# Six PSUM banks for the feed-forward tiles, and attention one second-layer tile later

### What does this kernel compute?

```python
def attn(x):                        # x is layernorm(x) here
    V = x @ wv.T + bv
    pos = x @ w3d.T + b3d           # three coordinates a token
    scores = causal(-pairwise_l2(pos) * scale)
    return (softmax(scores) @ V) @ wo.T + bo

def ffn(x):                         # x is layernorm(x) here
    h = concatenate([x, -x], axis=-1)
    h = relu(s0 * (h @ sign(k0))) * 2        # 512 -> 1024
    h = relu(s1 * (h @ sign(k1))) * 2        # 1024 -> 1024
    return s2 * (h @ sign(k2))               # 1024 -> 256

x = x + attn(layernorm(x))
x = x + ffn(layernorm(x))
```

### What was edited?

The feed-forward tiles rotate through six PSUM banks instead of three; the three banks of position coordinates, which only the work ahead of the loop uses, become the last three of the six. Because of this sharing the first pass of the loop is written out, with a wait before its fourth first-layer tile. On TensorE, attention tiles 0 and 1 come after six second-layer tiles and tiles 2 and 3 after seven, and the transposes of the normalised result go behind the first half of layer three, right ahead of the value products. VectorE's and ScalarE's lists are reordered: on VectorE the normalisation for batch n+2 (`normalize1_t`) goes ahead of the low half of tile 6, its low half (`xn1_lo`) and `normalize2` stand ahead of the low half of tile 7, and `finish(n, 0)` goes ahead of `h_lo`.

```diff
-FBANKS = 3
+FBANKS = 6
...
-        fbank = [psum(f"fbank{i}", [P, 512]) for i in range(FBANKS)]
-        coord_bank = [psum(f"coord_bank{c}", [P, SEQ]) for c in range(COORDS)]
+        fbank = [psum(f"fbank{i}", [P, SEQ]) for i in range(FBANKS)]
+        coord_bank = fbank[FBANKS - COORDS:]
...
# ScalarE
-                for m in range(3, 7):
+                for m in range(3, 6):
                     relu_hi(n, NF + m)
                 if ahead:
                     xn1_hi(n + 2)
+                relu_hi(n, NF + 6)
                 relu_hi(n, NF + 7)
                 if attention:
                     h_hi(n + 1)
...
# VectorE
                 relu_lo(n, NF + 4)
+                relu_lo(n, NF + 5)
                 if attention:
                     for t in range(2):
                         softmax_factor(n + 1, t)
                         residual(n + 1, t)
                         ln2_stats(n + 1, t)
-                relu_lo(n, NF + 5)
+                if ahead:
+                    normalize1_t(n + 2)
+                relu_lo(n, NF + 6)
                 if attention:
                     for t in range(2, NT):
                         softmax_factor(n + 1, t)
...
                     ln2_var(n + 1)
                 if ahead:
-                    normalize1_t(n + 2)
-                relu_lo(n, NF + 6)
+                    xn1_lo(n + 2)
                 if attention:
                     normalize2(n + 1)
-                if ahead:
-                    xn1_lo(n + 2)
                 relu_lo(n, NF + 7)
+                finish(n, 0)
                 if attention:
                     h_lo(n + 1)
-                finish(n, 0)
...
# TensorE
-            def body(n, attention, ahead):
+            def body(n, attention, ahead, first=False):
                 for m in range(NF):
+                    if first and m == FBANKS - COORDS:
+                        pe.wait_ge(v_done, 2 * NT)
+                        pe.wait_ge(pos_done, 2 * NT)
                     layer0(n, m)
-                for m in range(0, 5):
+                for m in range(0, 6):
                     layer1(n, m)
                 if attention:
                     attend(n + 1, 0)
                     attend(n + 1, 1)
-                layer1(n, 5)
+                layer1(n, 6)
                 if attention:
                     attend(n + 1, 2)
                     attend(n + 1, 3)
-                layer1(n, 6)
                 layer1(n, 7)
+                layer2(n, 0)
                 if attention:
                     pe.wait_ge(x1_done, n * NT + 2 * NT)
                     turn_xn2(n + 1)
-                layer2(n, 0)
                 if ahead:
                     pe.wait_ge(h_done, n * ND + 2 * ND)
                     values(n + 2, 0)
```

More of the change, by code:

```diff
@@ L1285, in body @@
                 layer2(n, 1, [1], None if attention else coord_bank[0])
-            with pe.Fori(0, BATCHES - 2) as n:
+            body(0, True, True, True)
+            with pe.Fori(1, BATCHES - 2) as n:
                 body(n, True, True)
```

### What does the profiler show before the change?

How to read it: one execution, slowest core, us unless ns; L and a number is a source line. 1 busy time by engine, 2 the same in 40 slices (tenths; PEclk the granted TensorE clock), 3 DMA queues, 4 the chain that set the end, 5 groups by cost and what they waited for, 6 DMA issues and landing times.

```text
span 453.9 us, 7095 instructions
## 1 busy us (share of the span) xinstructions
PE 418.7 (92%) x2408; PEld 237.2 (52%) x2408; DVE 283.7 (63%) x664; ACT 217.3 (48%) x374; POOL 100.2 (22%) x120
## 2 busy tenths in 40 slices
PE   5757996999989998999989999799989999899997
PEld 3334542575446743575435844466435844474445
DVE  5899855666568475666666574876667555845122
ACT  2355578035943288034942279134962289114210
POOL 3778004200061004210061001510061002200000
PEclk9879999899999999899989999999999999999999
DMA  4704130113411062123411043113410040001001
GB/s 137 224 0 138 49 129 35 48 71 93 139 46 46 24 185 46 46 68 94 139 46 46 24 144 87 46 46 81 125 35 15 24 139 1 1 21 74 1 0 48
DMA packets 28255, 31.33 MB, mean 69 GB/s; under 512 B 9544, under 2 KB 24016, under 8 KB 28240
## 3 DMA queue, kind: packets, MB, share of 16 engines
q1 hardware_dynamic: 28080, 31.14, 22.4%
q10 hardware_dynamic: 160, 0.01, 0.0%
HBM read 22.68 MB, written 4.26 MB: 59 GB/s over the span
## 4 chain that ended last, share of the span: by engine, by line
PE 52%; ACT 18%; DVE 11%; DMA 11%; issue 6%; SPq 1%; POOL 0%; DVEq 0%; ACTq 0%
PE fbank L1129 29%; PE fbank L1153 10%; ACT square L533 9%; PE mbank L1102 6%; DMA coords_wide<-coords_dram 5%; DVE probs_lo L775 5%; DMA coords_dram<-pos 4%; PE mbank L1070 4%; ACT r L568 2%; ACT dist L539 2%; ACT probs L546 2%; ACT L539 2%; PE mbank L1113 2%; DMA scales<-L_ffn_s_dram 1%; DVE v L712 1%
## 5 line engine op out<-in xcount | busy, mean ns | idle before, releaser
L1129 PE MATMUL fbank<-r,w 128*128 128x512 f16 x1024 | 228.7, 384 | 0.0
L1129 PEld LDWEIGHTS fbank<-r,w 128*128 128x128 f16 x1024 | 101.3, 99 | 121.1 <-issue 5.5
L825 DVE SCALAR_TENSOR_TENSOR r<-fbank,r 128x512 f16<-128x512 f32 x128 | 87.7, 689 | 101.8 <-ACT r L568 101.8
L568 ACT ACTIVATE r<-fbank 128x512 f16<-128x512 f32 x128 | 75.8, 594 | 157.1 <-PE fbank L1129 156.9
L1153 PE MATMUL fbank<-w,r 128*128 128x256 f16 x496 | 57.5, 273 | 0.0
L1129 PE MATMUL fbank<-h_t,w 128*128 128x512 f16 x256 | 56.6, 379 | 0.0
L533 ACT ACTIVATE square<-coords_wide,pos_neg 128x128 f32<-128x128 f32 (+3 forms) x84 | 53.6, 722 | 4.2 <-DMA coords_wide<-coords_dram 4.2
L1153 PEld LDWEIGHTS fbank<-w,r 128*128 128x128 f16 x496 | 48.5, 98 | 5.9 <-DVE r L825 0.2
L1102 PE MATMUL mbank<-v,probs_hi 128*128 128x257 f16 x160 | 28.4, 279 | 18.9 <-DVE probs_lo L775 18.5
L1129 PEld LDWEIGHTS fbank<-h_t,w 128*128 128x128 f16 x256 | 24.9, 98 | 28.6 <-DVE r L825 7.2
L399 POOL TENSOR_TENSOR norm<-ve,neg_half 128x4 f32<-128x4 f32 x8 | 8.1, 1012 | 139.4 <-DVE ve L672 139.4
(11 more groups left out here) (132 smaller groups left out, 353.3 us busy)
## 6 DMA issues: line engine op xcount, KB each, us to landing
coords_wide<-coords_dram SPq DMA_DIRECT2D x7, 768.0 KB, 4.7
x_keep<-L_attn_x_dram SPq DMA_DIRECT2D x8, 512.0 KB, 3.5
x_cur<-x_new SPq DMA_DIRECT2D x8, 512.0 KB, 3.0
out_dram<-y SPq DMA_DIRECT2D x15, 256.0 KB, 2.2
x_in<-L_attn_x_dram SPq DMA_DIRECT2D x7, 512.0 KB, 4.4
x_t<-L_attn_x_turned_dram SPq DMA_DIRECT2D x6, 512.0 KB, 3.4
norm_wide<-norms_dram SPq DMA_DIRECT2D x6, 512.0 KB, 4.0
k_bits<-L_ffn_k_dram SPq DMA_DIRECT2D x1, 1024.0 KB, 9.8
```

Source lines behind the costliest of these rows:

```text
L568: nc.scalar.activation(r[:, 0, use % NF, :], fbank[use % FBANKS][:, :], ACT.Relu)\
L825: nc.vector.scalar_tensor_tensor(out=r[:, 1, use % NF, :], in0=fbank[use % FBANKS][:, :], scalar=0.0, in1=r[:, 0, use % NF, :], op0=ALU.ma ...
L1129: last = nc.tensor.matmul(fbank[use % FBANKS][:, :], weights[:, k, m * P:(m + 1) * P], source[:, part, k, :], start=(k == 0 and part == 0) ...
```

### How fast was the old version?

| what | value |
|---|---|
| median of three runs | 456.17 us (455.62 to 457.27) |
| span of the profiled execution, first to last instruction | 453.9 us |
| TensorE matmul busy | 418.7 us, 92% |
| VectorE busy | 283.7 us, 63% |
| ScalarE busy | 217.3 us, 48% |
| GpSimd busy | 100.2 us, 22% |
| mean granted TensorE clock | 0.977 of full speed |

### What was expected?

TensorE was taken as the loop's bound, without gaps except for the attention weights' low half. From 456.2 us, minus 21 gained, plus 25 of new waits and 5 for the clock, came 465 us, range 455 to 472.

### Faster or slower?

Run time went up by 2.8%.

The changed kernel takes 468.72 us (median of four runs, 465.14 to 469.7) against 456.62 us (455.62 to 457.27): slower, with a ratio of 1.028 and a 95% interval of 1.024 to 1.033.

A forecast was written before the change was run, and what follows sets the result against it.

The forecast's parts named there:

- The seven waits for the attention weights: TensorE's loop waits for the weights' low half, about 16.5 us; one more 3.5 us tile covers all but about 0.5 us.
- The clock had fallen in three passes before: Behind attention-weight waits a tile of about 3.5 us takes 5.30 us; three such falls, about 5 us, counted as gainable.
- The six banks would release nothing: The three added banks themselves release nothing, since no second-layer tile waits for a bank.
- The second normalisation would end 6.8 us after the last attention matmul: On VectorE, normalisation ends at 6.8 us instead of 6.3 us; the low half of tile 7 follows at 7.4 us.
- TensorE would stand 2.4 us: Layer three's first half waits for tile 7, about 2.4 us in six passes and about 1 us in the seventh.
- The value products would wait 1.6 us in six passes: Directly behind the transposes, value products need the turned input's low half; TensorE stands about 1.6 us in six passes.
- The clock was allowed 5 us behind the new waits: Two waits within 7 us can bring TensorE's clock down, as in three of seven passes before; 5 us allowed.
- The strongest way to the other side: VectorE reaches tile 7's low half in time, clock stays up: about 446 us; faster by over 0.5% got chance 0.15.

### Why was the prediction right, and by how much its terms were off?

The main cause of the measured 468.72 us is the order of VectorE's list, together with the new place of the transposes. Layer three now has to wait for the low half of second-layer tile 7, which VectorE makes only after the second normalisation (14.5 us in seven passes), and the value products stand directly behind the transposes whose result they need (9.6 us in six passes). The clock fell in five passes behind these waits (8.4 us). The gain that the change also has, 16.5 us of waits for the attention weights and three falls of 5.0 us, is smaller. Two runs show it: with the low half of tile 7 alone put ahead of the second normalisation the kernel took 448.63 us instead of 468.72 us, and with the value products also moved behind one more quarter of layer three 443.24 us, under the 456 us of before. The later value products alone gave 458.39 us.

The forecast was 465 us, from 455 to 472 us, slower; the steps one by one:

- The seven waits for the attention weights, 16.5 us, would be covered by one more tile except for 0.5 us. Right: none is left in the loop.
- The clock had fallen in three passes before, at 5 us together. Right: of the six passes with value products, each taken without its wait, three took 1.70, 1.69 and 1.64 us more than the others.
- The six banks would release nothing. Right: with the banks alone changed the kernel took 455.24 us, a ratio of 0.999 (0.996 to 1.003). That was with the old order; the new order was not run with three banks, so what the six do there is not shown.
- The second normalisation would end 6.8 us after the last attention matmul, and the low half of tile 7 7.4 us after it. In the third pass they ended 6.79 us and 7.38 us after it. TensorE would stand 2.4 us: it stood 2.3 to 2.5 us, and 0.6 us in the seventh pass, where 1 us was forecast. Adding up VectorE's list, op by op, at the durations of the old trace was enough for this.
- The value products would wait 1.6 us in six passes. They waited 1.4 to 1.7 us.
- The clock was allowed 5 us behind the new waits. It cost 8.4 us. This is the term that was mis-sized: five passes fell, by about 1.7 us each, where the allowance was that of the three falls before. The waits were known, but not in how many passes the clock falls behind them.

The sum of 465 us came out 3.7 us short; of this 3.4 us are the clock's (8.4 instead of 5 us), 1.2 us are a rest that no row names, and 0.4 us the kernel before, at 456.62 instead of 456.17 us; the waits were 1.4 us shorter than forecast (25 us of new ones and 0.5 us of old ones, against 24.1 us). That it came so close is in part luck: no row gave the number of falls, the terms are those of one profile, and the four runs of the changed kernel lie 4.6 us apart.

The strongest way to the other side, 446 us with only the value products' wait left (456.2 - 21 + 6 x 1.6 gives 444.8), needed VectorE to reach tile 7 in time. The change's order didn't allow that, but the run that swaps those two steps comes near it: it took 448.63 us, with 3.0 us of the first wait left and no fall of the clock.

The prediction held because it asked not only whether the move covers the wait it was aimed at, but also, for each engine, what now stands ahead of the needed step in its list.

### What carries over to other kernels?

When work is moved to cover a wait, write down for each engine what now stands ahead of the step that the bounding engine needs next, with durations from the trace: here the rest of the change was a gain, and the place of one step in VectorE's list, worth 20 us of 469 us, turned it into a loss. A producer whose consumer is the bounding engine goes ahead of work that is needed later, above all ahead of work that itself waits for a third engine: here the low half of tile 7 could run while GpSimd made the factor that the normalisation needs. Before adding PSUM banks, look in the view of waits whether a matmul waits for one: in the loop of the old order TensorE waited for nothing but the attention weights, and doubling the banks there left the time the same (a ratio of 0.999).

### What did the runs show of the hardware?

After a wait, TensorE's clock may fall to its lower level, and the length of the wait alone does not decide it. In the kernel before it fell behind waits of 1.95, 2.06 and 3.95 us and held behind one of 2.74 us; with the value products moved, the same 2.49 us gave a fall in two passes and none in three. A fall cost 1.4 to 1.8 us (in the third pass of the changed kernel 18 matmuls in 3.80 us instead of 2.14 us, at a granted clock of 0.55). A wait of 1.6 us before the value products, behind one of 0.4 to 0.7 us, brought no fall in six passes. The Trainium skill (page "TensorE: Matmul & The Clock Gate", section "What's actually happening") gives the clock two levels, 1.2 and 2.4 GHz; the stretches here agree, with second-layer matmuls 0.43 us apart at the one and 0.22 us at the other. In which passes the clock falls stays open.
